# One transposed term fewer in the fold of a convolution, one VectorE sum more

### What does this kernel compute?

```python
kv = jnp.einsum('bhil,bhjl->bijhl', k_, v_)          # k = v = ctx, 32 heads of 8
y = jnp.fft.irfft(jnp.fft.rfft(kv, n=1024) * jnp.fft.rfft(ssm_kernel, n=1024), n=1024)[..., :512]
out = y + kv * D[None, None, None, :, None]
out = jnp.einsum('bijhl,bhil->bjhl', out, q_)        # sum over i: the query products
```

### What was edited?

The product that went to `c_zb[:, 0]` is written to 128 columns of the chunk's own PSUM bank that the convolution leaves free. A new VectorE addition puts it onto the term `c_za[:, 2]`, and the signal that the terms are ready is raised by that addition, which is now the last operation. The fold transposes five terms.

```diff
-        c_zb = sbc("c_zb", [P, NC, ND - 2, W])
+        c_zb = sbc("c_zb", [P, NC, ND - 3, W])
...
-        c_z = sem("c_terms_ready")
+        c_z, c_sp = sem("c_terms_ready"), sem("c_far_terms_in_place")
...
                 terms = [c_za[:, c, n] for n in range(3)]
-                terms += [c_zb[:, c, d] for d in range(ND - 2)]
+                terms += [c_zb[:, c, d] for d in range(ND - 3)]
...
-                z2, y2 = zb[:, 1], y[:, 1]
+                z2, y2 = zb[:, 0], y[:, 1]
+                spare = ps[:, bank, KV_MID:KV_MID + W]
...
                 for a0, a1 in ((0, DH - 1), (DH - 1, DH)):
                     to = (a0 + 1) % DH * B
-                    last = nc.vector.tensor_tensor(zb[:, 0, to:to + (a1 - a0) * B],
-                                                   y[:, 0, 1, a0 * B:a1 * B], q[:, a0 * B:a1 * B], ALU.mult)
+                    nc.vector.tensor_tensor(spare[:, to:to + (a1 - a0) * B],
+                                            y[:, 0, 1, a0 * B:a1 * B], q[:, a0 * B:a1 * B], ALU.mult).then_inc(c_sp, 1)
...
-                    q[:, DH // 2 * B:EXT * B].rearrange("p (two w) -> p two w", two=2), ALU.mult)
+                    q[:, DH // 2 * B:EXT * B].rearrange("p (two w) -> p two w", two=2), ALU.mult).then_inc(c_sp, 1)
                 dve.wait_ge(c_pr, (h * 4 + (c + 1)) * 2)
-                nc.vector.tensor_tensor(za[:, 0:2], y[:, 1], za[:, 0:2], ALU.add).then_inc(c_z, 1)
+                nc.vector.tensor_tensor(za[:, 0:2], y[:, 1], za[:, 0:2], ALU.add)
+                dve.wait_ge(c_sp, (h * 4 + (c + 1)) * 3)
+                nc.vector.tensor_tensor(za[:, 2], spare, za[:, 2], ALU.add).then_inc(c_z, 1)
```

### What does the profiler show before the change?

How to read it: one execution, slowest core, us unless ns; L and a number is a source line. 1 busy time by engine, 2 the same in 40 slices (tenths; PEclk the granted TensorE clock), 3 DMA queues, 4 the chain that set the end, 5 groups by cost and what they waited for, 6 DMA issues and landing times.

```text
span 1253.1 us, 26466 instructions
## 1 busy us (share of the span) xinstructions
PE 1143.1 (91%) x8368; PEld 1001.5 (80%) x8369; DVE 693.5 (55%) x2067; ACT 458.0 (37%) x774; POOL 793.1 (63%) x583
## 2 busy tenths in 40 slices
PE   6883999999999999959999899999999999869885
PEld 5773999999999999857777678888888888757764
DVE  4782878786776878666542223232323232367776
ACT  3785324343333334242221233333333333223332
POOL 5899887877878686201758954667745630375652
PEclk9996999999999999969999899999999999999998
DMA  8997366666666674393988666656556533467762
GB/s 278 291 286 227 84 161 180 179 201 185 178 181 182 178 201 130 132 352 105 339 315 290 238 231 231 201 161 230 178 167 201 167 101 109 155 208 239 247 202 67
DMA packets 111129, 250.22 MB, mean 200 GB/s; under 512 B 12385, under 2 KB 12385, under 8 KB 108497
## 3 DMA queue, kind: packets, MB, share of 16 engines
q1 hardware_dynamic: 98224, 187.48, 47.6%
q0 software_dynamic: 12832, 61.88, 14.3%
HBM read 152.94 MB, written 96.37 MB: 199 GB/s over the span
## 4 chain that ended last, share of the span: by engine, by line
PE 69%; POOL 12%; DVE 8%; issue 6%; DMA 4%; ACT 2%; SPq 0%; POOLq 0%; DVEq 0%; ACTq 0%
PE ps L765 26%; PE ps L655 19%; PE ps L710 7%; PE ps L669 6%; POOL o_g L1508 4%; PE ps L755 3%; PE ps L613 2%; POOL sorted_rows L1458 2%; PE ps L642 2%; POOL a_diag L1378 2%; POOL n_rstd L1389 2%; PE ps L747 1%; DMA a_xT<-in_x_segments_columns 1%; PE ps L723 1%; POOL a_x L1385 1%
## 5 line engine op out<-in xcount | busy, mean ns | idle before, releaser
L1425 POOL TENSOR_TENSOR c_kvl<-c_kv,c_kvh 128x2304 fp32r<-128x2304 f32 x32 | 165.4, 5168 | 70.2 <-ACT c_kvh L841 68.9
L655 PE MATMUL ps<-c_kvh,c_gh 128*128 128x256 f32 (+1 forms) x640 | 201.4, 315 | 8.9 <-DVE c_za L1079 8.7
L765 PE MATMUL ps<-e_ws,e_xTh 128*128 x632 | 205.3, 406 | 2.9 <-DVE e_xTl L1049 2.2
L710 PE MATMUL ps<-m_xTh,e_ws 128*128 128x512 f32 x512 | 164.5, 400 | 29.6 <-DVE m_xTl L1049 29.6
L655 PE MATMUL ps<-c_kvh,c_gl 128*128 128x256 f32 (+1 forms) x640 | 190.6, 298 | 0.0
L655 PE MATMUL ps<-c_kvl,c_gh 128*128 128x256 f32 (+1 forms) x640 | 190.3, 297 | 0.0
L1471 POOL TENSOR_TENSOR e_ws<-e_w,one 128x3072 fp32r<-128x3072 f32 x17 | 90.1, 5303 | 117.3 <-PE ps L765 117.0
L710 PEld LDWEIGHTS ps<-m_xTh,e_ws 128*128 128x128 f32 x512 | 98.8, 193 | 52.8 <-DVE m_xTl L1049 16.2
L765 PEld LDWEIGHTS ps<-e_ws,e_xTh 128*128 128x128 f32 x632 | 114.0, 190 | 24.3 <-issue 3.4
L1060 DVE TENSOR_TENSOR c_zb<-ps,c_qT 128x160 f32<-128x160 f32 (+2 forms) x384 | 70.3, 238 | 113.0 <-PE ps L655 89.5
L655 PEld LDWEIGHTS ps<-c_kvh,c_gh 128*128 128x128 f32 x640 | 122.3, 191 | 11.3 <-DVE c_za L1079 5.8
(11 more groups left out here) (165 smaller groups left out, 2379.2 us busy)
## 6 DMA issues: line engine op xcount, KB each, us to landing
e_w<-in_weights POOLq DMA_DIRECT2D x18, 1536.0 KB, 7.1
sorted_rows<-zeros SPq DMA_DIRECT2D x16, 1280.0 KB, 6.0
e_x<-sorted_rows SPq DMA_DIRECT2D x79, 256.0 KB, 2.7
sorted_results<-m_x SPq DMA_DIRECT2D x79, 256.0 KB, 2.0
c_kT<-in_ctx SPq DMA_DIRECT2D x32, 384.0 KB, 5.9
a_xT<-in_x_segments_columns SPq DMA_DIRECT2D x32, 256.0 KB, 4.2
a_x<-in_x_segments SPq DMA_DIRECT2D x32, 256.0 KB
x_reversed<-a_x SPq DMA_DIRECT2D x64, 128.0 KB, 3.4
```

Of the source, the lines that this page charges most:

```text
L655: last = nc.tensor.matmul(acc, a[:, u % 4, g], b[:, u % 2, m, lo:hi], start=(n == 0), stop=(n == 3 * (NC - c) - 1))
L710: last = nc.tensor.matmul(ps[:, 4 + 2 * (j % 2) + w, :], a, b[:, :, c], start=(n == 0), stop=(n == 3 * NC - 1))
L765: last = nc.tensor.matmul(bank, a[:, c * P:(c + 1) * P], b, start=(n == 0), stop=(n == 3 * rows - 1))
L1425: nc.gpsimd.tensor_tensor(c_kvl[:, u % 2], c_kv[:, u % 2], c_kvh[:, u % 2].bitcast(F32), ALU.subtract).then_inc(c_kvld, 1)
```

### How fast was the old version?

| what | value |
|---|---|
| median of three runs | 1253.26 us (1249.03 to 1257.91) |
| the profiled execution's own time | 1254.72 us |
| its span in the profile | 1253.1 us |
| TensorE matmul busy | 1143.1 us (91%) |
| VectorE busy | 693.5 us (55%) |
| between 300 and 400 us, in the convolution: TensorE, VectorE | 97.98 and 76.35 us |
| the convolution's matmuls (L655) in the chain that ended last | 19% of the span |
| the fold's transposes (L669) in that chain | 6% of the span |

### Did it help?

New time over old: 1.0166, so slower.

The changed kernel takes 1276.21 us (median of 5 runs, 1270.66 to 1277.11) against 1254.37 us for the kernel before (5 runs, 1249.03 to 1257.91). The ratio of the runs is estimated at 1.0166, with a 95% interval of 1.0139 to 1.0194. The profiled execution of the changed kernel took 1270.66 us, with a span of 1269.1 us; it is the fastest of the five, so its trace shows 16.0 us of the difference of the medians, 21.8 us.

What follows compares the result with a forecast made beforehand. TensorE and a ring through VectorE were taken to bound the kernel at about the same length. Two term jobs and one fold, +0.40 - 0.11 = +0.29 us a head, +9.3 us over 32 heads, gave 1262 us, range 1252 to 1272 us.

Steps and rivals of the forecast that it cites:

- a ring that grows by 0.29 us a head: Convolution, chunk 0 through VectorE to next chunk 0: two term jobs and one fold, +0.40 - 0.11 = +0.29 us a head.
- The rival case: VectorE's ring has slack in most heads: all 14.1 us come off, 1239 us; held less likely, faster by over 1%: 0.06.
- the four transposes: Folds on TensorE: one transpose less per chunk, 128 x 0.11 = 14.1 us; three a head become a TensorE wait.
- the sum itself: Whole kernel: +0.29 us a head from the longer ring, over 32 heads +9.3 us, giving 1262 us.

### Why was the prediction wrong?

The prediction said: slower, 1262 us, 1252 to 1272 us, from a ring that grows by 0.29 us a head. The way was right; the time, 1276.2 us, lies 4 us above its range.

The main cause is the one that it named. The convolution runs head by head, and VectorE makes the terms of chunk 1, the residual and the terms of chunk 2 one after the other; the next head's chunk 0 waits for the last of them. The added sum stands twice in that ring, and of four transposes saved only one does. The heads grew from 12.48 to 12.76 us, by 0.28 us, where 0.29 us had been forecast: 9.0 us over 32 heads, the largest single part of the 21.8 us between the medians. That this ring sets the time of a head was shown by taking the residual's 1.9 us out of it and changing nothing else: the changed kernel fell from 1276.2 to 1244.2 us, its heads to 11.91 us. With the sum kept and the sixth transpose put back the heads took 12.88 us, one transpose more and not four.

The rival case, that VectorE had slack in most heads and all of the 14.1 us would come off, fell: TensorE waited about 0.7 us or more in nearly every head. The kernel before had no slack either: with the residual moved its heads became 0.10 us shorter, so the ring bound it already, if barely. Where the ring is gone, the four transposes are worth 0.47 us a head, where 0.44 us (14.1 us over 32 heads) had been forecast.

The step that failed is the sum itself: "over 32 heads +9.3 us" took the longer ring as all that the change brings. In the traces the heads lost 14.7 us, of which 8.4 us are the ring; 6.3 us, which the sum put at nothing without a reason, lie in three single heads (6.6 us, less 0.4 us behind one of them). Two are the turns of the loop, where TensorE's loop of eight heads begins again. They cost 5.58 and 6.47 us over a head in place of 3.37 and 3.53 us. The third is head 3, 1.5 us dearer.

The turns are dear because the change also moves TensorE's program. The loop got shorter, and its start moved from instruction 3303 of the compiled program to 3259. In the kernel before the loop ran without one packet on TensorE's instruction queue between 305 and 495 us; after, 14 came. TensorE stalled twice at each turn, the second time after seven matmuls, and each of the four stalls ended 2.2 to 3.1 us after a packet on that queue began. With 44 instructions that wait for nothing put ahead of the loop, and the rest of the change kept, 33 packets were left of 51, the turns cost 2.94 and 2.76 us, and the median was 1269.6 us, within the forecast range. The Trainium skill, "Runtime: NRT & Kernel Launch", section "Instruction fetch mechanics", says that TensorE's instruction memory holds 2048 instructions, is refilled in 16 KiB blocks, and that a taken branch to a target outside the current window of two pages stalls until it has been fetched. The packets here are of that size (0.84 MB in 51), and TensorE stalled at the turn. The window of two pages does not agree with the kernel before: a turn of its loop ran some 1600 matmuls and weight loads, and none was loaded anew between 305 and 495 us.

Head 3 is dear because of the clock. TensorE's wait for VectorE grew from 1.16 to 1.90 us in the first heads, and behind the third such wait the granted clock was 0.50, the 1.2 GHz level, from 169.7 to 173.0 us; behind the first turn it was 0.50 to 0.52, behind the second 0.56 (411 to 416 us), so that a part of the turns' cost is matmuls at half speed.

Three things stay open. Which of the waits is followed by a fall of the clock is not shown: behind the first two waits of 1.90 us it stayed at 1.00. The profiled execution was the fastest of five, so some 6 us of the difference of the medians lie in executions without a trace; their mean granted clocks were lower (0.957 to 0.960 against 0.961), and lowest in the slowest two, which fits more time at half speed and does not show it. And the 6.6 us that the loop's old place won in the median are only 1.0 us between the two profiled executions: the work behind the convolution began 6.2 us earlier, and that work, which the change does not touch, took some 5 us longer.

### What carries over to other kernels?

An engine at 97% busy can still be tied to another engine's chain that is just as long. Follow that ring from the signal back to the signal, count how often the added and the removed work stand in it, and look first for work in it that could stand elsewhere: here moving the residual to the end of VectorE's list of jobs was worth 32 us, more than the change took away or added. When a change alters the number of instructions in or ahead of a long loop, look at the loop's turns and at the instruction queue in both traces before you blame the work, and where a single head sticks out, look at the granted clock.

### What was not expected of the hardware?

- A shorter program was dearer to load: 51 instruction packets in place of 34, with 128 matmuls less. Moving the loop by 44 instructions gave 33.
- A stall of 2.2 us in TensorE could cost more than itself: with a second stall after seven matmuls, the granted clock was 0.50 to 0.52 for the next 7 us. In another kernel a stall of as much (2.16 us), with no second one, left the clock at 1.00.
- Loads of the loop in each turn cost the turns nothing in one kernel (the one before with 128 instructions more ahead of its loop: 52 packets, turns of 3.0 and 3.1 us) and went with 2 to 3 us more a turn in another (the changed one: 51 packets). The difference seen is that the dear one stalls a second time, after seven matmuls, and runs at half the clock behind it.
